# One Trainium2 core: attention regrouped from four heads by 256 queries to eight heads by 128 queries a step

## The chip, the cores and the metric

The kernel runs on one core of one Trainium2 chip. The metric is device time in microseconds (us). Three runs of the kernel before gave 386.54, 388.35 and 394.02 us, median 388.35.

## The reference

One transformer layer over 4 batches of 256 tokens with 256 features. Attention: 32 heads of size 8, 256 queries against 256 context keys, with a rotary turn of queries and keys. Then a mixture of experts: 64 experts, the 8 best for each token, at most 128 tokens each. The core of it:

```
q = rope(layernorm(x) @ Wq); k, v = split(ctx @ Wkv); k = rope(k)
w = softmax(q @ k.T / sqrt(8))                  # per head: 256 x 256
x = x + tanh(g_xattn) * ((w @ v) @ Wout + bout)
probs = softmax(layernorm(x) @ router.T); top 8 of 64
h = silu(xe @ gate) * (xe @ up); ye = h @ down  # xe: the tokens of an expert
x = x + tanh(g_ffn) * sum_k topw[k] * ye[k]
```

All of it is in float32, but for the small bf16 products that count how many tokens chose an expert.

## The kernel before

The program is written by hand, engine by engine: each engine has its own list of instructions in a fixed order, and semaphores tie them together. Nothing is reordered by a planner.

**Attention steps.** ITEMS = 32 items: item n is batch n // 8 and a group of four heads (n % 8), for 256 queries. Each passes through a chain. `logits` (L537) multiplies queries by keys, two heads in each of two 32-row strips of the PE array, one half step for each 128 queries. `row_max` (L848, DVE) takes the negated maximum of every row and writes it into the padded query buffer `qp`. The job `TT` (L479 to L489) turns that buffer, for two items at a time, into `qq` by way of PSUM and an ACT copy (L699). `shifted` (L550) forms the product again, transposed and with the maximum subtracted, in two halves; both write the one buffer `psST`. `expo` (L717, ACT) takes the exponential of a half. `pv` (L565) multiplies by the values, four heads in four 32-column strips. `evac_ot` (L721, ACT) and `ot` (L574, PE) turn the result, and `norm` (L857 and L859, DVE) divides by the sum.

**Order within a step.** PE, in step n (L577 to L594): `logits(n, 0)`, `shifted(n-3, 0)`, `pv(n-4)`, the first jobs, `logits(n, 1)`, `shifted(n-3, 1)`, `ot(n-4)`, the second jobs. DVE (L996 to L1005): `row_max(n, 0)`, small work, `row_max(n, 1)`, `norm(n-4)`, small work. ACT (L733 to L748): `expo` half 0, `evac_ot`, first jobs, `expo` half 1, second jobs. Jobs are the projections and transposes: `ctxT`, `kv0`, `kv1` and `KK` for keys and values, `xnT`, `q` and `QQ` for queries, `attnT`, `wout`, `ynT`, `logit` and `rank` for the output projection and the router. All of them, `TT` too, pass through one PSUM bank, `psX`, in one order (`USES`).

**Router.** After a batch, the small work on DVE runs through the parts r0 to r3 (residual and statistics, L865), y (second norm), c0 to c4 (choice of the experts, L894), i0, i1, w0, p0 to p4 (places, L938). GpSimd (POOL) takes a root (L1148), weighs the rows, and writes 256 tokens with 16 indirect DMAs (L1174) to `slots` in HBM. POOL also rotates q and k (L352 to L358). The order on POOL is L1195 to L1218.

**Experts.** When all scatters have landed (SP waits at L416), SP loads the slots of an expert, PE, ACT and DVE do its three products (L620 on), and POOL scatters its rows to `terms`. Then the eight terms of each token are read and added (L1060 on).

## Time and profile before

| what | value |
|---|---|
| median of three runs | 388.35 us |
| the profiled execution | 388.92 us |
| its span in the trace | 387.1 us |
| granted TensorE clock, mean | 0.876 |
| PE busy | 293.7 us (76%) |
| DVE busy | 205.4 us (53%) |
| POOL busy | 182.9 us (47%) |
| ACT busy | 169.4 us (44%) |

The time outside the span is 388.92 - 387.1 = 1.8 us. PE is the TensorE matmuls and PEld its weight loads, which run beside them. Shares are means over the stages: first inputs, 32 attention steps, the last tokens' router, 64 experts, the sum of the terms. Each float32 matmul leaves two records (and two weight loads) in the trace, each transpose one. A row of a timeline gives its start and its length in us, the engine, the line, the operation, the tile written and read, and in brackets how long the engine stood idle before it and what ended that.

### The profile page before, as it was taken

The page shows a single profiled execution, that of the slowest core. Times are in us where ns is not written, and L with a number is a line of the kernel's source. Part 1 is how long each engine was busy: PE and PEld are TensorE (multiplying, and loading weights), DVE is VectorE, ACT ScalarE, POOL GpSimd, SP SyncE. Part 2 cuts the span into 40 slices and gives each one's busy share as a digit, 9 for nine tenths or more (in the row PEclk, how much of TensorE's full clock was granted, in tenths as well). Part 3 has the DMA queues.
Part 4 walks back from the last instruction along what each step waited for, and adds up shares of the span by engine and source line. Part 5 has one row for each costly group of instructions (what it writes and reads, how often), then busy time and mean ns, then how long its engine had stood idle before and what let it go on. Part 6 is the DMA issues. An engine that isn't in the chain of part 4 may idle for free. (4 is left out here: it accounts for less than half of the span.)

```text
span 387.1 us, 7113 instructions
## 1 busy us (share of the span) xinstructions
PE 293.7 (76%) x2206; PEld 203.3 (53%) x2206; DVE 205.4 (53%) x513; ACT 169.4 (44%) x342; POOL 182.9 (47%) x214
## 2 busy tenths in 40 slices
PE   3759999999999899999996320039999999994000
PEld 1324455655666465655554220029999999993000
DVE  4434655544867766774733240015656656662497
ACT  2430666566567656666464030004545554553000
POOL 6580450043304374724277777703666666676000
PEclk9965999999999999999999655558999999998555
DMA  7999999999700011402043339779899777732995
GB/s 208 378 401 386 290 215 219 265 385 384 259 31 2 19 64 63 154 31 83 22 150 115 122 125 318 252 235 377 310 352 349 247 231 230 224 113 95 356 425 196
DMA packets 54158, 83.99 MB, mean 217 GB/s; under 512 B 5730, under 2 KB 48075, under 8 KB 53104
## 3 DMA queue, kind: packets, MB, share of 16 engines
q1 hardware_dynamic: 46960, 64.44, 52.4%
q0 software_dynamic: 7168, 19.17, 13.2%
q8 instruction: 16, 0.26, 0.3%
q14 instruction: 14, 0.11, 0.1%
HBM read 42.41 MB, written 42.99 MB: 221 GB/s over the span
## 5 line engine op out<-in xcount | busy, mean ns | idle before, releaser
L848 DVE TENSOR_REDUCE qp<-psS 128x4 f32<-128x1024 f32 x64 | 78.3, 1224 | 64.2 <-PE psS L537 64.0
L717 ACT ACTIVATE probs<-psST 128x1024 f32<-128x1024 f32 x64 | 65.7, 1026 | 51.1 <-PE psST L550 51.1
L1223 POOL DMA_INDIRECT terms<-ye,xe x64 | 62.2, 973 | 41.8 <-issue 39.2
L537 PE MATMUL psS<-kbd,qq 32*128 32x512 f32 x256 | 75.3, 669 | 2.3 <-ACT kbd L704 2.3
L1174 POOL DMA_INDIRECT slots<-rows,idx x64 | 63.0, 985 | 28.2 <-issue 23.4
L550 PE MATMUL psST<-qq,kbd 32*128 32x256 f32 x512 | 72.4, 399 | 1.2 <-ACT probs L717 0.9
L636 PE MATMUL psS<-wgu,xeT 128*128 (+1 forms) x256 | 54.3, 336 | 0.1
L550 PEld LDWEIGHTS psST<-qq,kbd 32*128 32x128 f32 x512 | 44.8, 184 | 13.5 <-issue 5.9
L629 PE MATMUL psS<-identf,xe 128*128 128x128 f32 x128 | 25.8, 285 | 29.9 <-DMA xe<-slots 29.9
L1029 DVE COPY xeT<-psS 128x256 f32<-128x256 f32 x64 | 27.2, 424 | 30.2 <-PE psS L629 28.3
L636 PEld LDWEIGHTS psS<-wgu,xeT 128*128 128x128 f32 x256 | 42.0, 198 | 0.5 <-DVE xeT L1029 0.5
L629 PEld LDWEIGHTS psS<-identf,xe 128*128 128x128 f32 x128 | 24.6, 196 | 33.6 <-issue 30.3
L776 ACT ACTIVATE sg<-psS 128x96 f32<-128x96 f32 x64 | 16.1, 251 | 56.1 <-PE psS L636 56.1
L782 ACT ACTIVATE ye<-psST,xe 128x256 f32<-128x256 f32 x64 | 30.4, 475 | 22.0 <-PE psST L648 21.4
L648 PE MATMUL psST<-wd,hT 96*128 (+1 forms) x128 | 38.2, 381 | 0.0
L565 PE MATMUL psO<-probs,vaug 128*32 128x256 f32 x512 | 34.3, 385 | 1.7 <-DVE attn L859 0.9
L1034 DVE TENSOR_TENSOR hsb<-psS,sg 128x96 f32<-128x96 f32 x64 | 16.5, 258 | 35.1 <-ACT sg L776 35.1
L537 PEld LDWEIGHTS psS<-kbd,qq 32*128 32x128 f32 x256 | 20.3, 191 | 19.5 <-issue 15.5
L1067 DVE TENSOR_TENSOR fin<-fin 128x1024 f32<-128x1024 f32 (+2 forms) x24 | 18.1, 777 | 12.0 <-DMA fin<-terms 10.6
L565 PEld LDWEIGHTS psO<-probs,vaug 128*32 128x32 f32 x512 | 13.4, 109 | 17.7 <-issue 11.3
L648 PEld LDWEIGHTS psST<-wd,hT 96*128 96x128 f32 x128 | 19.3, 191 | 2.5 <-DVE hT L1039 0.2
L352 POOL TENSOR_TENSOR rt<-qsb,cosT 128x512 f32<-128x512 f32 x3 | 3.8, 1276 | 28.9 <-ACT qsb L686 28.9
(150 smaller groups left out, 359.7 us busy)
## 6 DMA issues: line engine op xcount, KB each, us to landing
slots<-zrow SPq DMA_DIRECT2D x1, 12288.0 KB, 37.3
xe<-slots SPq DMA_DIRECT2D x64, 192.0 KB, 3.4
wgu<-in_L_ffn_gate_up_proj SPq DMA_DIRECT2D x24, 384.0 KB
terms<-zrow SPq DMA_DIRECT2D x8, 1024.0 KB, 10.7
fin<-terms SPq DMA_DIRECT2D x8, 1024.0 KB, 11.9
wd<-in_L_ffn_down_proj SPq DMA_DIRECT2D x4, 1536.0 KB, 24.2
wgu<-in_L_ffn_gate_up_proj SPq DMA_DIRECT2D x2, 1536.0 KB, 13.8
slots<-rows,idx POOLq DMA_INDIRECT x64
```

What stands on the lines that cost most here:

```text
L537: pe.matmul(psS[t][:, i * 2 * N:(i + 1) * 2 * N], qq[mine, o % 2, N + t * P:N + (t + 1) * P], kbd[mine, o % 4, :, :].rearrange("p h k -> p ...
L550: ins = pe.matmul(psST[:, here:here + N], kbd[mine, o % 4, h, kc * P:(kc + 1) * P], qq[mine, o % 2, 0:N], start=True, stop=True)
L565: last = pe.matmul(psO[32 * j:32 * j + 32, 0:N], vaug[:, b % 2, kc, (4 * g + j) * VCOLS:(4 * g + j + 1) * VCOLS], probs[:, n % 2, here:her ...
L629: last = pe.transpose(bank_xT[par][:, c * C:(c + 1) * C], xe[:, r, c:D:DC], identf[:])
L636: last = pe.matmul(bank_gu[par][:, 0:I2], xeT[:, par, c * C:(c + 1) * C], wgu[:, e, c * I2:(c + 1) * I2], start=(c == 0), stop=(c == DC - 1))
L648: pe.matmul(bank_y[par][:, 0:D], hT[0:I, par, :], wd[0:I, e, :], start=True, stop=True).then_inc(y_full, 1)
L717: act.activation(probs[:, n % 2, h * 4 * N:(h + 1) * 4 * N], psST[:], ACT.Exp, scale=SCALE).then_inc(exp_done, 1)
L782: act.activation(ye[:, r % YES, :], bank_y[r % 2][:, 0:D], ACT.Copy, scale=xe[:, r, bass.ds(D + e, 1)]).then_inc(ye_ready, 1)
L848: dve.tensor_reduce(qp[:, b % 2, t, :].rearrange("p (h r) -> p h r", r=HROWS)[:, 4 * g:4 * g + 4, HD], psS[t][:].rearrange("p (h k) -> p h ...
L1029: dve.tensor_copy(xeT[:, par, :], bank_xT[par][:, 0:DC * C]).then_inc(xeT_ready, 1)
L1174: pool.indirect_dma_start(out=slots, out_offset=bass.IndirectOffsetOnAxis(ap=idx[:, e % 2, t, n:n + 1], axis=0), in_=rows[:, e % 2, t, :], ...
L1223: pool.indirect_dma_start(out=terms, out_offset=bass.IndirectOffsetOnAxis(ap=xe[:, e % RING, ID + e:ID + e + 1].bitcast(U32), axis=0), in_ ...
```

## The change

An item is now eight heads for 128 queries: OCTS = 4 items make a unit (a tile of 128 tokens), UNITS = 8 units make the whole. A step has as many `logits` matmuls as before, 512 columns wide each. `shifted` and `pv` have twice as many matmuls, 128 columns wide where there were 256. `pv` puts two heads into one 32-column strip: the values lie in 48 columns for two heads with zeros between them, and the second head accumulates onto the first. `ot` is one transpose where there were two. `TT` is a job of every step: it turns the maxima of item n-1 and the bare queries of item n+2, in the upper half of the bank `psO`, which `pv` and `ot` also use. Because of the shared bank, `norm` waits for the `TT` of its step, and the ACT copy of `TT` waits for `norm`. `shifted` runs two steps behind `logits` and `pv` three, where they ran three and four. A step's halves are now heads 0 to 3 and 4 to 7, and the first half of `shifted` is p = 1, so that it lies in other row strips than `logits` of p = 0. The jobs of the router are made for a tile of 128 tokens each, with new places in the steps, and 8 indirect DMAs follow for each tile. The wait for `psX` is split in two counters (jobs that ACT empties, jobs that DVE empties). At the start, first jobs use the banks that the steps don't use yet, and all four `KK` of batch 0 come before step 0.

Below is the core of the diff; "..." marks what is left out, removed lines too but for the first.

```
-VCOLS = 32
+PCOLS = 48
+KRING = 6
 PAIR = 2
-AHEAD_ST = 3
-AHEAD_PV = 4
+AHEAD_ST = 2
...
+        STEPS = ITEMS + 4
+        BY_DVE = ("wout", "logit", "rank")
+        def place_of(n):
+            return n // G, n // OCTS % TB, n % OCTS, n // OCTS
...
         def first_jobs(n):
             b, g = divmod(n, G)
+            jobs = []
+            if g == 0 and b >= 1:
+                jobs.append(("attnT", 2 * b - 2))
+            if g == 0 and b + 1 < B:
+                jobs.append(("ctxT", b + 1))
             if g == 1 and b + 1 < B:
...
+                jobs.append(("xnT", b + 1))
+            if g == 2 and 1 <= b < B:
+                jobs.append(("KK", OCTS * b + 3))
+            if g in (3, 4) and b + 1 < B:
+                jobs.append(("kv0" if g == 3 else "kv1", b + 1))
             if g == 5 and 1 <= b < B:
...
+                jobs.append(("attnT", 2 * b - 1))
+            return jobs
         def second_jobs(n):
             b, g = divmod(n, G)
...
+            even, odd = 2 * b - 2, 2 * b - 1
+            if g == 0:
+                return [("logit", odd - 2)] if b >= 2 else []
+            if g == 1:
+                return ([("rank", odd - 2)] if b >= 2 else []) + ([("wout", even)] if b >= 1 else [])
+            if g == 2 and b + 1 < B:
                 return [("q", b + 1)]
...
+            if (g == 3 and 1 <= b < B) or n == ITEMS + 2:
+                return [("ynT", even)]
+            if (g == 4 and 1 <= b < B) or n == ITEMS + 3:
+                return [("logit", even)]
             if g == 5 and 1 <= b < B:
...
+                return [("rank", even), ("wout", odd)]
+            following = [("KK", OCTS * (b + 1) + o) for o in ((0, 1) if g == 6 else (2,))] if g in (6, 7) and b + 1 < B else []
+            return ([("ynT", odd)] if g == 7 and 1 <= b < B else []) + following
+        START = [("ctxT", 0), ("kv0", 0), ("kv1", 0), ("xnT", 0), ("q", 0), ("QQ", 0)] + [("KK", o) for o in range(OCTS)]
+        END = [("attnT", UNITS - 1), ("wout", UNITS - 1), ("rank", UNITS - 2), ("ynT", UNITS - 1), ("logit", UNITS - 1),
+               ("rank", UNITS - 1)]
...
+        first_homes = {("kv0", 0): "S0a", ("kv1", 0): "S0b", ("xnT", 0): "S1a", ("q", 0): "S1b", ("KK", 0): "STa",
+                 ("KK", 1): "STb", ("KK", 2): "S0a", ("KK", 3): "S0b"}
...
+            spot = first_homes.get(group[0], "O" if group[0][0] == "TT" else "X")
+            start = N if group[0][0] == "TT" else 0
...
+            for u in range(UNITS - 2):
+                sp.wait_ge(scattered[u % 2], 16 * TOPK * (u // 2 + 1))
...
                 elif name == "TT":
...
+                    if 0 <= b - 1 < ITEMS:
+                        mb, mt, mo, mu = place_of(b - 1)
+                        pe.wait_ge(max_done, 2 * b)
+                        last = pe.transpose(to[:, 0:P], qp[:, mb % 2, mt, mo * P:(mo + 1) * P], identf[:])
+                    if b + 2 < ITEMS:
+                        nb, nt, no, nu = place_of(b + 2)
+                        pe.wait_ge(q_rot, nb + 1)
...
+            def logits(n, p):
+                b, t, o, u = place_of(n)
+                octet = OCTS * b + o
+                if n == 0 and p == 0:
+                    taken_away(("KK", 3))
+                if p == 0:
+                    taken_away(("TT", n - 2) if n > 1 else ("QQ", 0))
+                    taken_away(("KK", octet))
+                need(pe, max_done, 2 * n + p - 1)
                 for i in range(PAIR):
...
+                    mine = quad_rows(p, i)
+                    pe.matmul(psS[p][:, i * 2 * N:(i + 1) * 2 * N], qq[mine, 2 + n % 2, :],
+                              kbd[mine, octet % KRING, :, :].rearrange("p h k -> p (h k)"), start=True,
+                              stop=True).then_inc(s_full, 1)
+            def shifted(n, p):
+                b, t, o, u = place_of(n)
+                slot = (OCTS * b + o) % KRING
+                if p == 1:
+                    taken_away(("TT", n + 1))
+                need(pe, exp_done, 2 * n + 1 - p)
+                for h in range(2):
+                    for kc in range(TB):
+                        for i in range(PAIR):
+                            mine = quad_rows(p, i)
+                            here = i * 2 * N + h * N + kc * P
+                            ins = pe.matmul(psST[:, here:here + P], kbd[mine, slot, h, kc * P:(kc + 1) * P],
+                                            qq[mine, n % 2, :], start=True, stop=True)
+                            if h == 1 and kc == TB - 1:
+                                ins.then_inc(st_full, 1)
             def pv(n):
...
+                b, t, o, u = place_of(n)
                 pe.wait_ge(exp_done, 2 * n + 2)
                 need(pe, normed, n)
...
+                if n + AHEAD_PV - 1 <= ITEMS:
+                    taken_away(("TT", n + AHEAD_PV - 1))
+                if n % G == 0:
                     pe.wait_ge(v_ready, TB * (b + 1))
...
+                for h in range(2):
+                    for kc in range(TB):
+                        for r in range(4):
+                            here = r * 2 * N + h * N + kc * P
+                            cols = (4 * o + r) * PCOLS + HROWS * h
+                            last = pe.matmul(psO[32 * r:32 * r + 32, 0:P], vaug[:, b % 2, kc, cols:cols + 32],
+                                             probs[:, n % 2, here:here + P], start=(h == 0 and kc == 0),
+                                             stop=(h == 1 and kc == TB - 1))
                 last.then_inc(pv_done, 1)
             def ot(n):
                 pe.wait_ge(ot_ready, n + 1)
...
+                pe.transpose(ps_ot, otsb[:, n % 2, :], identf[:]).then_inc(ot_turned, 1)
             def step(n):
                 new, mid, old = item(n, 0), item(n, AHEAD_ST), item(n, AHEAD_PV)
                 if new is not None:
                     logits(new, 0)
                 if mid is not None:
...
+                    shifted(mid, 1)
                 if old is not None:
                     pv(old)
                 for job in first_jobs(n):
...
                 if new is not None:
                     logits(new, 1)
                 if mid is not None:
...
+                    shifted(mid, 0)
                 if old is not None:
                     ot(old)
+                if n <= ITEMS:
+                    do("TT", n)
                 for job in second_jobs(n):
                     do(*job)
...
+                    need(act, normed, b - AHEAD_PV + 1)
...
+            def expo(n, p):
+                half = 2 * n + 1 - p
+                act.wait_ge(st_full, 2 * (half + 1))
+                if p == 1:
                     need(act, pv_done, n - 1)
...
+                act.activation(probs[:, n % 2, p * 4 * N:(p + 1) * 4 * N], psST[:], ACT.Exp, scale=SCALE).then_inc(exp_done, 1)
...
             def norm(n):
...
+                b, t, o, u = place_of(n)
+                heads = ps_ot.rearrange("p (j c) -> p j c", c=HROWS)
                 dve.wait_ge(ot_turned, n + 1)
...
+                if n + AHEAD_PV <= ITEMS:
+                    dve.wait_ge(x_full, use["TT", n + AHEAD_PV] + 1)
+                dve.reciprocal(rden[:], heads[:, :, DEN]).then_inc(rden_done, 1)
...
+            BESIDE = {(1, 1): ["r0"], (2, 0): ["r1", "r2", "r3"], (3, 0): ["y0"], (4, 1): ["c0", "c1"],
+                      (5, 0): ["c2", "c3", "c4"], (5, 1): ["p0", "p1"],
+                      (6, 1): ["i0", "i1", "w0", "w1", "p2", "p3", "p4"]}
+            BESIDE_LAST = {(1, 1): ["r0"], (2, 0): ["r1", "r2", "r3"], (2, 1): ["y0"], (3, 1): ["c0", "c1"]}
...
+                for u in range(UNITS - 1):
+                    table = BESIDE_LAST if u == UNITS - 2 else BESIDE
+                    work(u, table.get((n - OCTS * (u + 2), where), []))
...
+            final = UNITS - 1
+            work(final - 1, ["c2", "c3", "c4"])
+            work(final, ["r0", "r1", "r2", "r3"])
+            work(final - 1, ["p0", "p1", "i0", "i1", "w0", "w1", "p2", "p3", "p4"])
+            work(final, ["y0", "c0", "c1", "c2", "c3", "c4", "i0", "i1", "w0", "w1", "p0", "p1", "p2", "p3", "p4"])
...
+            def count(u):
+                hold(pool, x_full, use["rank", u] + 1)
+                pool.tensor_tensor(seen[:], seen[:], chosenb[:], ALU.add).then_inc(seen_done, 1)
+            def scatter(u, part):
+                pool.wait_ge(weighed, u + 1)
+                pool.wait_ge(ids_ready, u + 1)
+                hold(pool, idx_ready, u + 1)
+                for n in part:
+                    pool.indirect_dma_start(out=slots, out_offset=bass.IndirectOffsetOnAxis(ap=idx[:, u % 2, n:n + 1], axis=0),
+                                            in_=rows[:, u % 2, :], in_offset=None, bounds_check=E * C - 1,
+                                            oob_is_err=False).then_inc(scattered[u % 2], 16)
             def bias(b):
...
             for b in range(B):
+                even, odd, past = 2 * b - 2, 2 * b - 1, 2 * b - 3
+                if past >= 0:
+                    count(past)
+                if b >= 1:
+                    root(even)
+                if past >= 0:
+                    scatter(past, range(1))
                 if b + 1 < B:
                     if b >= 1:
                         clear_maxima(b + 1)
                     rotate(b + 1, "q")
...
+                    if past >= 0:
+                        scatter(past, range(1, 4))
                     rotate(b + 1, "k")
                     bias(b + 1)
+                    if past >= 0:
+                        scatter(past, range(4, TOPK))
+                elif past >= 0:
+                    scatter(past, range(1, TOPK))
                 if b >= 1:
...
+                    if b == 1:
+                        pool.wait_ge(slots_filled, 16)
+                    count(even)
+                    scatter(even, range(1))
+                    root(odd)
+                    scatter(even, range(1, TOPK))
+            count(UNITS - 3)
+            scatter(UNITS - 3, range(2))
+            root(UNITS - 2)
+            scatter(UNITS - 3, range(2, 6))
+            root(UNITS - 1)
+            scatter(UNITS - 3, range(6, TOPK))
+            for u in (UNITS - 2, UNITS - 1):
+                count(u)
+                scatter(u, range(TOPK))
```

## Rows read from the trace of the kernel before

**Rows 1.** Busy by stretch: PE, PEld, DVE, ACT, POOL; granted clock, DMA share, GB/s.
```profile
67.20:110.40 43.20, 42.77 (x398) 25.41 (x396) 24.44 (x43) 28.10 (x45) 10.50 (x11) 1.00 0.94 299
110.40:154.60 44.20, 42.82 (x411) 26.38 (x412) 30.96 (x65) 28.67 (x50) 19.89 (x23) 1.00 0.09 32
...
257.80:354.00 96.20, 94.90 (x576) 87.61 (x576) 55.73 (x192) 46.47 (x128) 60.30 (x62) 0.97 0.79 260
```

**Rows 2.** Timeline, start of each and its length, around steps 31 and 32.
```profile
190.65 1.07 PE L565 MATMUL psO<-probs,vaug 128*32 128x256 f32 x16
...
191.65 0.70 PE L537 MATMUL psS<-kbd,qq 32*128 32x512 f32 x2
...
192.85 1.23 DVE L848 TENSOR_REDUCE qp<-psS 128x4 f32<-128x1024 f32 x1 [0.83 <-PE psS L537]
...
193.05 1.03 ACT L717 ACTIVATE probs<-psST 128x1024 f32<-128x1024 f32 x1 [0.89 <-PE psST L550]
...
193.99 0.20 DVE L857 RECIPROCAL rden<-psO 128x8 f32<-128x8 f32 x1
...
194.12 1.13 PE L550 MATMUL psST<-qq,kbd 32*128 32x256 f32 x8 [0.31 <-ACT probs L717]
194.22 0.22 DVE L859 TENSOR_TENSOR attn<-psO,rden 128x64 f32<-128x64 f32 x1
...
195.19 1.07 PE L565 MATMUL psO<-probs,vaug 128*32 128x256 f32 x16
195.33 1.02 ACT L717 ACTIVATE probs<-psST 128x1024 f32<-128x1024 f32 x1 [0.78 <-PE psST L550]
```

**Rows 3.** Timeline of PE in step 15, with a job between `pv` and `logits`.
```profile
105.09 1.07 PE L565 MATMUL psO<-probs,vaug 128*32 128x256 f32 x16
...
106.10 0.66 PE L495 MATMUL psX<-identf,kp 128*128 128x128 f32 x4
...
106.68 0.70 PE L537 MATMUL psS<-kbd,qq 32*128 32x512 f32 x2
```

**Rows 4.** Timeline of loads and narrow matmuls; then L550's durations (ns min/median/max).
```profile
113.22 0.97 PEld L516 LDWEIGHTS psX<-wrT,xT 128*128 128x128 f32 x8
...
196.56 1.13 PE L550 MATMUL psST<-qq,kbd 32*128 32x256 f32 x8
...
L550 PE MATMUL psST<-qq,kbd x8: 374/374/478, 196.6 to 197.3; 32*128 32x256 f32 x8
```

**Rows 5.** Groups by line and shape, 60 to 180 us: busy us, mean ns.
```profile
L721 ACT COPY otsb<-psO 128x256 f32<-128x256 f32 x22 | 8.2, 371 | 1.0 <-PE psO L565 1.0
```

**Rows 6.** Timeline: the first `logits`, and the second `logits` of step 3.
```profile
25.66 3.78 PE L537 MATMUL psS<-kbd,qq 32*128 32x512 f32 x8 [1.75 <-ACT kbd L704]
...
42.82 1.13 PE L537 MATMUL psS<-kbd,qq 32*128 32x512 f32 x4
```

**Rows 7.** Timeline: small work on DVE and POOL, then the tail of the router.
```profile
203.10 0.46 DVE L926 TENSOR_TENSOR_SCAN cut<-chosen 128x64 f32<-128x64 f32 x2
...
206.25 0.17 DVE L962 TENSOR_SCALAR idx<-best 128x16 uint32<-128x16 f32 x1
...
208.67 1.01 POOL L1174 DMA_INDIRECT slots<-rows,idx  x1 [0.59 <-issue]
...
219.93 0.74 POOL L1148 TENSOR_TENSOR rstd<-mv,half_neg 128x2 f32<-128x2 f32 x1
...
230.50 0.38 DVE L962 TENSOR_SCALAR idx<-best 128x16 uint32<-128x16 f32 x1
...
232.14 1.01 POOL L1174 DMA_INDIRECT slots<-rows,idx  x1 [0.58 <-issue]
...
251.34 0.97 POOL L1174 DMA_INDIRECT slots<-rows,idx  x1 [0.30 <-issue]
```

**Rows 8.** The chain that ended last, by start and length: the experts' start.
```profile
251.34 3.93 DMA slots<-rows,idx
255.33 2.35 DMA xe<-slots
```

More of the change, by code:

```diff
@@ new lines, in flamingo @@
+        START = [("ctxT", 0), ("kv0", 0), ("kv1", 0), ("xnT", 0), ("q", 0), ("QQ", 0)] + [("KK", o) for o in range(OCTS)]
+        END = [("attnT", UNITS - 1), ("wout", UNITS - 1), ("rank", UNITS - 2), ("ynT", UNITS - 1), ("logit", UNITS - 1),
+               ("rank", UNITS - 1)]
+        WIDTH = {"xnT": 2 * N, "q": 2 * N, "kv0": 2 * N, "kv1": 2 * N, "logit": E, "rank": E}
+        in_turn = [[job] for job in START]
+        for n in range(STEPS):
+            in_turn += [first_jobs(n), [("TT", n)] if n <= ITEMS else [], second_jobs(n)]
@@ new lines, in flamingo @@
+        home, after, freed, filled, group_in, counts = {}, {}, {}, {}, {}, {"act": 0, "dve": 0}
+        for group in in_turn:
+            spot = first_homes.get(group[0], "O" if group[0][0] == "TT" else "X")
+            start = N if group[0][0] == "TT" else 0
+            for job in group:
+                width = WIDTH.get(job[0], N)
+                home[job], after[job] = banks[spot][:, start:start + width], group_in.get(spot, [])
+                filled[job] = use[group[-1]] + 1
+                start += width
+                by = "dve" if job[0] in BY_DVE else "act"
+                counts[by] += 1
+                freed[job] = (xd_free if by == "dve" else xa_free, counts[by])
+            assert start <= 2 * N and len({job[0] in BY_DVE for job in group}) == 1
+            group_in[spot] = group
@@ L451, in _, with taken_away @@
             pe.wait_ge(consts, 1)
+            def taken_away(job):
+                pe.wait_ge(*freed[job])
             def do(name, b):
-                need(pe, psx_free, use[name, b])
+                to = home[name, b]
+                for job in after[name, b][-1:]:
+                    taken_away(job)
                 if name == "xnT":
@@ L502, in do @@
                 elif name == "wout":
-                    for t in range(TB):
-                        for c in range(DC):
-                            last = pe.matmul(psX[:, t * D:(t + 1) * D], attnT[:, c, t * P:(t + 1) * P],
-                                             wout[:, c * D:(c + 1) * D], start=(c == 0), stop=(c == DC - 1))
+                    taken_away(("attnT", b))
+                    for c in range(DC):
+                        last = pe.matmul(to[:, 0:D], attnT[:, c, :], wout[:, c * D:(c + 1) * D], start=(c == 0),
+                                         stop=(c == DC - 1))
@@ L609, in _ @@
             do("QQ", 0)
-            do("KK", 0)
+            for o in range(OCTS):
+                do("KK", o)
             pe.wait_ge(wrT_ready, 1)
@@ L710, in _ @@
-            BY_DVE = ("wout", "logit", "rank")
-            def expo(n, h):
-                act.wait_ge(st_full, 2 * (2 * n + h + 1))
-                if h == 0:
+                    for h in range(2):
+                        last = act.activation(kbd[:, b % KRING, h, :], frm, ACT.Copy, scale=parity[:, h:h + 1])
+                elif name == "attnT":
+                    last = act.copy(attnT[:].rearrange("p c n -> p (c n)"), frm)
+                last.then_inc(xa_free, 1)
+            def expo(n, p):
+                half = 2 * n + 1 - p
+                act.wait_ge(st_full, 2 * (half + 1))
+                if p == 1:
```

518 lines of the change are left out of this document (189 added, 329 removed).

## The prediction

> **What bounds the kernel now.** I read the page first (PE 76% busy, nothing else over 53%), then the busy times by stretch, the timeline of single steps, and the timeline of the tail. Batches 1 and 2 of attention, eight steps each, take 43.2 and 44.2 us, 5.4 to 5.5 us a step, with PE busy in 42.8 of each at the full clock [rows 1]. The reader should see there that PE sets the pace, but that "busy" contains drains: eight steps of two halves (1.07 each), `pv` (1.00), two transposes (0.22) and a change of shape (0.15) are 28 us, first jobs about 4.7, second jobs about 6.9, in sum 40, so some 4 us of a batch are waits already. Inside a step the pattern is `logits` and a half of `shifted` together, `pv`, jobs, then the other halves. The second bound is the pair `shifted` and `expo`, since both halves share `psST`: from a half's start to its exponential is 195.33 - 194.12 = 1.21 us, the exponential takes 1.02, and PE goes on 0.04 after it (193.05 + 1.03 to 194.12): 2.27 us a half, 4.54 a step [rows 2]. DVE is not the bound, but its order matters below. After attention the tail belongs to POOL: scatters at (251.34 - 232.14) / 15 = 1.28 us each, two bursts of 16 with a root and a wait between, until 251.34 [rows 7]; the landing of the last and the first load follow it [rows 8]. From there to the end nothing in the code is changed.
>
> **Matmuls that become narrower.** Eight records of 256 columns in two row strips are busy 1.13 us, the last 0.37 of it its own latency [rows 4]. The 0.76 left is a first uncovered load and three streams; eight loads of 128 columns in 0.97 us are (0.97 - 0.19) / 7 = 0.11 each, so the streams are (0.76 - 0.11) / 3 = 0.216. A 128-column record then streams in 0.108 against a load of 0.11: eight in a strip take 0.88 where four took 0.86, if the load goes on beside the stream as it does now. I take 0.03 us for a half of `shifted`. For `pv` the loads are 32 columns wide, a quarter, and hide: nothing; if that cover failed, 8 x 0.03 = 0.2 us a step. The bounds for `shifted` are zero and loads fully in the open, 8 x 0.1 = 0.8 us; I take the near one, since loads of the same width hide now. The second transpose of `ot` goes (0.1 us), and the stored copy of `ot` is half as wide; neither is on the path I come to. `TT` and `KK` have the same transposes in total. More but smaller ACT copies cost ACT some 0.1 us a step, and ACT stands idle half the time.
>
> **The wait that the change adds.** Walk step n from the start of `logits(n, 1)`. It is followed by `row_max` after 192.85 - 191.65 = 1.20 us. DVE runs in order, and `norm` stands behind that `row_max`: it ends 194.22 + 0.22 - 192.85 = 1.59 us after its start [rows 2]. In the kernel before, only the next `pv` but one job waited for it. Now the copy of `TT(n)` on ACT waits for it: hand-over 0.04, copy 0.37 (the shape is that of today's `evac_ot` [rows 5]), hand-over 0.04. `shifted(n-1, 1)` of the next step is therefore released at 3.24. PE could have been there at about 1.07 + 0.33 (three transposes) + 0.15 + the second jobs; those are 1.73 us at most (`q`), mostly under 1.0, so they and `logits(n+1, 0)` hide in the wait, and `shifted` runs after them. Behind the waiting `shifted` everything on PE is queued: `pv`, the first jobs, `logits(n+1, 1)`, and with that the next `row_max`. So the loop closes: `shifted` 195.19 - 194.12 = 1.07 plus 0.03, `pv` 191.65 - 190.65 = 1.00 [rows 2]. The period is 1.20 + 1.59 + 0.45 + 1.10 + 1.00 = 5.34 us, plus the first jobs, which lie in it uncovered.
>
> First jobs: four transposes cost (106.68 - 105.09) - 1.00 = 0.59 us with the change of array shape [rows 3]; two about 0.35; a `kv` is two streams of 512, 0.87 + 0.12 = 1.0. Batches 1 and 2 have 0.59 (`attnT`, `ctxT`), 0.59 (`xnT`), 0.35 (`KK`), 2.0 (`kv`), 0.35 (`attnT`) = 3.9 each, batch 3 three pairs, 1.05, steps 4 to 7 one `kv`, 1.0: together 9.8.
>
> DVE's small work lies between `norm` and the next `row_max` and has over 2 us of room. One place hasn't: the root of an odd tile stands on POOL behind the first scatter of the even one, whose places are ready only after `norm` of the step before. The double-width parts from i0 to p4 took 206.42 - 203.10 = 3.3 us, waits for ACT included [rows 7]; for one tile I estimate 1.9. Then 0.6 to the scatter, 1.0 for it, 0.74 for the root: 2.8 + 1.9 + 2.3 = 7.0 after `logits(n, 1)`, plus y's 0.4, where the next `row_max(, 1)` is due at 5.34 + 1.20 = 6.54: 0.9 late, in three batches 2.7.
>
> From the second `logits` of step 3 to that of step 31 are 28 periods: 28 x 5.34 + 9.8 + 2.7 = 162.0, against 191.65 - 42.82 = 148.8 now [rows 2, 6]: **+13.2 us**. This has error: 0.2 us a step is 5.6.
>
> **The start.** Freed banks let `kv1` and `q` go some 0.8 us earlier, `QQ` is half; four `KK` need four more ACT copies. I estimate `logits` starting 1.2 before 25.66 [rows 6]. But `shifted` and `pv` of the first items now come before the second `logits` of step 3 and cost about 3.3 there, at the low clock in part: **+2.1** (0 to +4). The step saved for this appears in the tail.
>
> **The tail.** I count from `logits(31, 1)`. Then `shifted` of items 30 and 31, four halves at 2.27 plus two copies, and the last `pv` end at about 14, the last `norm` at 15.2. The places of tile 5 come 1.9 later, 17.1; the first scatter at 17.7. From there 24 scatters are queued where 32 were (208.67 to 251.34, with 232.14 as the restart [rows 7]). 23 x 1.28 = 29.4; the root of tile 6 adds 0.9; the root of tile 7 waits for `wout` of tile 7, which PE has queued behind `logit` of tile 6, itself behind that root: POOL idle 2.4 plus 1.0; two counts with restarts 1.7. The last scatter starts at 53.1, against 251.34 - 191.65 = 59.7: **-6.6** (-3 to -10). POOL is still the bound there: tile 7's places are ready near 38, long before its turn at 43. SP's loads of late weights wait for tile 5's scatters, near 36, against 231 - 192 = 39 now, and still end before the last scatter. The clock of the experts I leave: granted 0.97 over them [rows 1].
>
> **Sum.** 388.9 + 13.2 + 2.1 - 6.6 = **397.6 us**, made against the profiled 388.9, which is 0.6 over the median of the runs.
>
> **Rivals.** *The loop isn't closed by `norm`* (faster). If `row_max` and `norm` were no longer ahead of the copy, so that it starts less than 2.5 us after `logits(n, 1)`, the exponentials would set the pace: 4.54 + 0.41 = 4.95 a step, 138.6 for 28, with 2.7 and about 3 for uncovered jobs 144.3: -4.5, and the time 388.9 - 4.5 + 2.1 - 6.6 = 380. For it speaks that PE's own work would allow even less: the 40 us of a batch above, less eight transposes. Against it the order of DVE, which the change leaves, and the 1.14 us by which `norm` follows the start of `row_max` [rows 2]. Chance 0.18.
>
> *Loads don't hide behind 128-column streams* (much slower). Each half of `shifted` is then 0.8 longer. One half lies in the loop, the other delays the exponential that the copy stands behind, past 3.05: 28 x 0.8 = 22 and more: 420. The Trainium skill, "TensorE: Matmul & The Clock Gate", section on packing small matmuls, says that a weight load overlaps with running matmuls only where the row strip differs, which speaks against this change; another section there allows a load into the background buffer. By the first, four records of 256 columns would now take 4 x (0.216 + 0.11) = 1.30 us in a strip; the trace has 0.11 + 4 x 0.216 = 0.97, so it does not hold for these. Whether loads just as long as their stream hide fully, no row shows. Chance 0.10.
>
> *The forecast case* has 0.72: attention slower, tail shorter. Its own range is 389 to 408. About a third of it, where the stall is absent and the tail gives 9, is within 2%.
>
> **Chances.** 2% is about what a measurement tells from no change, 380.6 to 396.1 around the median. Slower: 0.45 of the forecast case and 0.10, 0.55. Faster: 0.13 of the first rival. Within: 0.27 and 0.05, 0.32. The range 383 to 408 takes in the forecast case and a part of the first rival, and leaves the loads out.
>
> **What would show it.** Right: the idle time before `shifted` is ended by the ACT copy of `qq`, and that copy's own idle time by the DVE `norm`; steps of 5.3 us without first jobs and 6.3 with a `kv`; a batch at 46 to 48 us; 24 scatters after the last item, the last about 53 us after the last second `logits`. Wrong: batches of 42 us or less, with the copy starting before `norm` ends or right behind the exponential; or a half of `shifted` over 1.5 us. What would break the sum is a `norm` that begins earlier than behind `row_max(n, 1)`, or a shorter hand-over than I took.

## The result, and the profile after

The changed kernel takes **412.4 us** (median of four runs, 410.3 to 416.7) against 388.8 for the kernel before: a ratio of 1.057, 95% interval 1.051 to 1.062, slower. A second set of runs of it gave 415.1 (410.0 to 416.6), 1.060 [1.050, 1.069]. 397.6 was forecast, 383 to 408 the range: the sign was right, the size was not. Ratios and intervals, here and below, leave out executions over 1.5% above the fastest of their kernel, medians don't. The execution whose trace is read below took 416.7 us (span 414.8), 4 above the median. The terms below are those of its span, and root_first, which has the same start and the same loop and whose traced execution lies at its median, is set beside it.

First the page: busy time of TensorE and its granted clock in 40 slices of 10.4 us, and the DMA queue that carries instructions.

```profile
PE 318.1 (77%) x3194; PEld 243.6 (59%) x3194; DVE 218.0 (53%) x569; ACT 169.9 (41%) x367; POOL 180.4 (43%) x212
...
PEclk9655899989998999999997555555999999999555
DMA  7999999999403012230403012987899877742795
...
q8 instruction: 24, 0.39, 0.4%
```

PE has 3194 matmul records where it had 2206, in 318.1 us where it was 293.7. But two things stand in the clock line that had no term in the forecast: digits below 9 inside attention, and a half clock (5) from about 223 us on, with 17 us of attention to go. The next view, busy time by stretch (PE, PEld, DVE, ACT, POOL, then granted clock, DMA share, GB/s), puts numbers to it.

```profile
48.20:78.50 30.30, 27.19 (x391) 18.86 (x390) 14.23 (x21) 16.74 (x30) 7.04 (x7) 1.00 1.12 201
78.50:86.30 7.80, 7.20 (x80) 5.06 (x79) 3.02 (x5) 3.33 (x6) 0.00 (x0) 0.78 1.08 366
86.30:121.70 35.40, 34.82 (x487) 25.33 (x486) 23.37 (x50) 21.23 (x40) 10.60 (x12) 1.00 0.66 228
121.70:130.30 8.60, 7.79 (x87) 5.44 (x83) 3.65 (x7) 4.13 (x9) 6.74 (x7) 0.82 0.31 115
130.30:217.30 87.00, 84.42 (x1203) 62.09 (x1202) 61.77 (x148) 50.19 (x95) 38.24 (x43) 1.00 0.17 63
217.30:241.00 23.70, 19.80 (x205) 15.33 (x200) 7.22 (x30) 8.05 (x17) 8.76 (x10) 0.61 0.18 65
```

[rows 1] had 1.00 over two whole batches. Here the 7.8 us from 78.5 and the 8.6 from 121.7 have 0.78 and 0.82, and the last steps 0.61. The kernel before had 1.00 in its last steps:

```profile
191.60:209.20 17.60, 15.47 (x155) 9.43 (x151) 7.46 (x33) 10.68 (x21) 13.37 (x17) 1.00 0.37 136
```

The marks that the forecast's sum used, in the traces of all kernels: the second `logits` of step 3 and of step 31, and then, counted from that last one, the start of the last `norm` and of the last scatter.

| kernel | step 3 | step 31 | 28 periods | last norm | last scatter | span |
|---|---|---|---|---|---|---|
| before | 42.8 | 191.7 | 148.8 | +18.7 | +59.7 | 387.1 |
| after | 48.2 | 217.3 | 169.1 | +22.5 | +59.9 | 414.8 |
| depth34 | 43.1 | 196.2 | 153.1 | +27.1 | +56.2 | 390.4 |
| norm_first | 47.4 | 203.7 | 156.3 | +22.8 | +60.3 | 402.9 |
| root_first | 47.2 | 213.4 | 166.2 | +22.8 | +56.2 | 406.8 |
| norm_root | 47.5 | 203.6 | 156.1 | +22.8 | +56.2 | 397.3 |
| warm_ladder | 47.6 | 215.4 | 167.8 | +19.6 | +60.0 | 412.9 |
| warm_root | 46.6 | 214.4 | 167.9 | +18.2 | +51.4 | 403.0 |
| depth34_root | 43.3 | 195.4 | 152.2 | +23.1 | +50.8 | 383.6 |
| quiet34 | 43.4 | 197.8 | 154.5 | +27.1 | +56.2 | 389.9 |
| spread34_root | 42.8 | 196.9 | 154.1 | +22.9 | +52.0 | 385.4 |
| spread_norm_root | 47.5 | 203.0 | 155.5 | +22.2 | +55.7 | 395.1 |

After against before in the two spans, 27.7 us in all: +5.4 up to step 3 (forecast +2.1), +20.3 in the 28 periods (+13.2), +0.2 from step 31 to the last scatter (-6.6), +1.8 from there to the end (137.6 against 135.8; forecast 0). In root_first the first two are +4.3 and +17.4.

**One period, by its rows.** The timeline of a step at the full clock with no first job:

```profile
189.94 0.70 PE L568 MATMUL psS<-kbd,qq 32*128 32x512 f32 x2
...
191.15 1.23 DVE L896 TENSOR_REDUCE qp<-psS 128x4 f32<-128x1024 f32 x1 [0.97 <-PE psS L568]
...
192.52 0.22 DVE L909 TENSOR_TENSOR attn<-psO,rden 128x64 f32<-128x64 f32 x1
192.83 0.37 ACT L749 COPY qq<-psO 128x256 f32<-128x256 f32 x1 [0.48 <-DVE attn L909]
193.25 1.16 PE L584 MATMUL psST<-qq,kbd 32*128 32x128 f32 x16 [0.60 <-ACT qq L749]
194.34 1.08 PE L603 MATMUL psO<-probs,vaug 128*32 128x128 f32 x32
...
195.35 0.70 PE L568 MATMUL psS<-kbd,qq 32*128 32x512 f32 x2
```

This is the predicted loop. `logits` to `row_max` 1.21, `row_max` and `norm` 192.74 - 191.15 = 1.59, hand-overs and copy 0.51, `shifted` 1.09, `pv` 1.01: 5.41 us (5.34 forecast). The brackets name it: the copy of `qq` waited for the DVE's `attn`, `shifted` for the copy. Nine of the 28 periods are 5.41 or 5.42; the others have first jobs in them, the root of an odd tile, or a stretch at the half clock.

How much PE waited, from 43 to 217 us (the waits view: in total, times, longest), for after, then for norm_first and depth34, whose steps 31 lie 13 and 21 us before the end of that stretch:

```profile
PE psST L584 <- ACT qq L749: 5.2, 13, 0.7
PE psX L544 <- DVE rows L936: 1.0, 2, 0.7
PE psO L603 <- issue: 0.8, 1, 0.8
```

```profile
PE psX L544 <- DVE rows L936: 4.9, 3, 1.8
...
PE psST L584 <- ACT qq L749: 0.3, 1, 0.3
```

```profile
PE psST L584 <- issue: 2.1, 1, 2.1
PE psX L544 <- DVE rows L936: 2.0, 3, 1.0
PE psO L603 <- issue: 1.8, 1, 1.8
```

The reader should see that 5.2 us of waits go with a loss of 16 (169.1 against 153.1). "Busy" counts the latency of the last record of a row (0.37 us in [rows 4]), so a wait that begins behind it shows only its last part. That the rest of the loop's slack lies there is argued, not measured.

**The last steps** at the half clock, after:

```profile
221.39 1.16 PE L584 MATMUL psST<-qq,kbd 32*128 32x128 f32 x16 [1.29 <-ACT qq L746]
222.48 1.78 PE L603 MATMUL psO<-probs,vaug 128*32 128x128 f32 x32
...
224.82 2.08 PE L584 MATMUL psST<-qq,kbd 32*128 32x128 f32 x16
...
236.76 1.94 PE L603 MATMUL psO<-probs,vaug 128*32 128x128 f32 x32
```

`shifted` takes 2.08 where it took 1.16 and `pv` 1.94 where it took 1.08: the lower level, 1.2 GHz. PE had stood idle for 0.55 and then 1.29 us within the 4 us before it fell, in the middle of the `pv` of 222.48.

### The profile page after: what moved, and what is told of

It is laid out like the page before. It is cut to its first block and busy times, and to the rows that moved or that the text cites. A ratio compares the mean times of both kernels' runs of the same rounds, so it can differ in the third digit from the quotient of the medians.

```text
span 414.8 us, 9405 instructions
## 1 busy us (share of the span) xinstructions
PE 318.1 (77%) x3194; PEld 243.6 (59%) x3194; DVE 218.0 (53%) x569; ACT 169.9 (41%) x367; POOL 180.4 (43%) x212
## 5 line engine op out<-in xcount | busy, mean ns | idle before, releaser
L584 PE MATMUL psST<-qq,kbd 32*128 32x128 f32 x1024 | 79.8, 296 | 7.4 <-ACT qq L749 5.2
L584 PEld LDWEIGHTS psST<-qq,kbd 32*128 32x128 f32 x1024 | 66.7, 198 | 28.6 <-ACT qq L749 23.6
L568 PE MATMUL psS<-kbd,qq 32*128 32x512 f32 x256 | 77.9, 687 | 2.0 <-ACT kbd L753 2.0
L603 PE MATMUL psO<-probs,vaug 128*32 128x128 f32 x1024 | 39.1, 298 | 0.8 <-issue 0.8
L1065 DVE COPY xeT<-psS 128x256 f32<-128x256 f32 x64 | 27.2, 425 | 22.2 <-PE psS L669 20.1
L823 ACT ACTIVATE sg<-psS 128x96 f32<-128x96 f32 x64 | 16.0, 250 | 47.2 <-PE psS L676 47.1
L603 PEld LDWEIGHTS psO<-probs,vaug 128*32 128x32 f32 x1024 | 28.9, 118 | 6.1 <-issue 2.4
L1185 POOL TENSOR_TENSOR rstd<-mv,half_neg 128x1 f32<-128x1 f32 x8 | 4.6, 579 | 42.4 <-DVE mv L931 42.3
```

Of the source, the lines that this page charges most:

```text
L568: pe.matmul(psS[p][:, i * 2 * N:(i + 1) * 2 * N], qq[mine, 2 + n % 2, :], kbd[mine, octet % KRING, :, :].rearrange("p h k -> p (h k)"), st ...
L584: ins = pe.matmul(psST[:, here:here + P], kbd[mine, slot, h, kc * P:(kc + 1) * P], qq[mine, n % 2, :], start=True, stop=True)
L603: last = pe.matmul(psO[32 * r:32 * r + 32, 0:P], vaug[:, b % 2, kc, cols:cols + 32], probs[:, n % 2, here:here + P], start=(h == 0 and kc ...
L1065: dve.tensor_copy(xeT[:, par, :], bank_xT[par][:, 0:DC * C]).then_inc(xeT_ready, 1)
```

## The experiments

**after_again**, the changed kernel once more.

> The changed kernel unchanged, for its time beside the variants and for a second trace. Theory A, a closed loop: norm of the step behind the second row_max, the ACT copy of TT behind norm, shifted and everything after it on PE behind that copy, gives a period of 5.41 us in steps without first jobs, as in the first trace, whatever the clock. Theory B, on top of it: PE waits long enough in that loop for its granted clock to fall, and the half-clock stretches (in the first trace one near 42, one near 84, one near 128 and from about 223 us on) cost the rest, some 12 us. Under B the second trace has stretches of granted clock at half again, mainly in the steps after the last logits, and its time is 410 to 413. Under A alone the clock stays at full through the 32 steps and the time is about 400.

415.1 us, ratio 1.060: the last steps are at half clock again, as theory B said, and the time is above its 410 to 413. The two traces agree to 0.5 us in every column of the table. A step is here counted from its second `logits` to the next one. The half clock visits single steps, not always the same: in the first trace steps 8 (7.84 us) and 15 (8.61), in the second steps 5 (7.75) and 15 (8.64); root_first, with the same loop, had 6.09 in step 8 and 7.24 in step 15, but 6.75 in step 5 for the 5.73 of the first trace. In the first trace the rows in which the clock fell, or before which it fell, are these:

```profile
81.80 1.77 PE L584 MATMUL psST<-qq,kbd 32*128 32x128 f32 x16 [0.60 <-ACT qq L749]
...
124.34 0.48 PE L544 MATMUL psX<-identf,rows 128*128 128x128 f32 x2 [0.69 <-DVE rows L936]
```

It isn't the closed loop alone that brings it: norm_first, whose loop is open, has 8.80 us in step 15, part of it at half clock.

**depth34**: the distances of before, all else of the change kept.

```
-AHEAD_ST = 2
-AHEAD_PV = 3
+AHEAD_ST = 3
+AHEAD_PV = 4
```

> Only the two depths are put back: shifted runs three steps behind logits and pv four. All else is the changed kernel: eight heads by 128 queries, 128-column matmuls, TT in every step. Theory (closed loop): shifted no longer waits for the copy of the step before; only pv does, so the loop is 1.20 + 1.59 + 0.45 + 1.00 = 4.24 us and PE sets the pace again, 5.0 to 5.3 us a step on average: 28 periods of about 147 where the changed kernel has 169, and the clock stays at full. The pipeline is one step longer at the end, +4. Time 390 to 395. Rival (the narrow matmuls, twice as many instructions and weight loads, are what costs): the steps stay at 5.4 and more, and the time is 412 to 416.

394.6 us, 1.010 [0.998, 1.022]. So tiles, narrower matmuls and `TT` in each step cost between nothing and two per cent, and the one step of distance costs 18 us. The time is as expected, the 28 periods (153.1) are not 147, and the clock did not stay at full throughout: two stalls on issue and one stretch at half clock lie between 59 and 73 us. The loop is open here: its short periods are 4.65 to 4.85 us, and the wait for `qq` at L584 is gone from the view above.

**norm_first**: DVE takes the old item's `norm` before the new item's second `row_max`; distances two and three.

```
-                if new is not None:
-                    row_max(new, 1)
                 if old is not None:
                     norm(old)
+                if new is not None:
+                    row_max(new, 1)
```

> Depths as in the changed kernel; on DVE norm of a step is put ahead of its second row_max, not behind it. Theory (closed loop through row_max and norm): norm ends about 2.05 us after the second logits where it ended at 2.8, the copy at 2.5, so the period is 4.6 plus first jobs and the exponentials (4.95) set the pace of steps without jobs: 0.4 us a step less, 11 in all, and less idle time on PE, so fewer stretches at half clock. Time 397 to 402. Rival (order on DVE is without effect, since shifted waits for the exponential or PE is the bound): 410 to 413.

402.0 us, 1.030 [1.024, 1.037], and the 28 periods fall from 169.1 to 156.3. Nothing but the order of `row_max` and `norm` on DVE was changed, so the `row_max` ahead of `norm` accounts for 10.4 us of the median. The short periods are 4.84 and 5.03 us. What PE now waits for is DVE's `rows` (4.9 us, 3.2 of it within the 28 periods).

**root_first**: behind the loop, POOL takes the root of tile 6 before the scatters of tile 5.

```
-            scatter(UNITS - 3, range(2))
             root(UNITS - 2)
-            scatter(UNITS - 3, range(2, 6))
+            scatter(UNITS - 3, range(6))
             root(UNITS - 1)
```

> Only the order on POOL after the last item: the root of tile 6 ahead of the first scatters of tile 5, not behind two of them, and the root of tile 7 behind six of them. Theory: in the tail the chain runs root 6, y0, ynT, logit 6, then attnT 7 behind it on PE, so it starts 3.9 us earlier; the scatters then follow each other with no gap: the last one starts 3 to 4.5 us earlier after the last row_max. Time 408 to 409.5. Rival (the tail is set by the places of tile 5 and 24 scatters alone, whatever the roots): under 1 us.

408.7 us, 1.049 [1.042, 1.056]. Step 31 to the last scatter 56.2 instead of 59.9. The first scatter of the burst and the last, after and then root_first:

```profile
242.60 0.99 POOL L1198 DMA_INDIRECT slots<-rows,idx  x1 [7.18 <-DVE idx L994]
...
277.25 0.97 POOL L1198 DMA_INDIRECT slots<-rows,idx  x1 [0.30 <-issue]
```

```profile
238.94 1.04 POOL L1198 DMA_INDIRECT slots<-rows,idx  x1 [2.28 <-DVE idx L994]
...
269.60 0.97 POOL L1198 DMA_INDIRECT slots<-rows,idx  x1 [0.30 <-issue]
```

The burst of 24 takes 34.7 us in after, where 35.4 was forecast, and 30.7 here. What had failed was its start: 25.3 us after the last second `logits`, not 17.7.

**norm_root**: both orders.

> The changed kernel with both small orders changed: norm ahead of the second row_max on VectorE, and the last root ahead of the scatters on GpSimd. Singly they gave -10.4 and -3.7 of 412.4. If the two losses are independent (one in the loop, one behind it): 397 to 400. If the ladder's half clock swallows the earlier root: 401 to 403.

398.7 us, 1.025 [1.018, 1.032]: as expected if the two losses are independent. Still 4 us over depth34 alone.

**warm_ladder**: matmuls that nobody reads, in the form of `logits`, in the steps behind the last logits and before each job behind the loop.

```
+            def filler():
+                for p in range(2):
+                    for i in range(PAIR):
+                        pe.matmul(psS[p][:, i * 2 * N:(i + 1) * 2 * N], qq[...], kbd[...], start=True, stop=True)
...
+                if n >= ITEMS:
+                    filler()
```

> The changed kernel with idle matmuls on TensorE behind its last logits: from step 32 on each half step, and each of the jobs after the loop, is preceded by four matmuls of the logits' form whose result nobody reads. Theory 'the ladder is longer than reckoned because the granted clock fell to half at about 223 us': the granted clock now stays at 1.00 through the ladder (217 to 240 us), the last norm lands about 17 us after the last logits and not 22.7, the tail is 3 to 6 us shorter, in all 406 to 410. Rival 'the ladder is long because its chain is': the clock rises, the last norm stays 22 to 26 us behind the last logits (the added matmuls lengthen it), in all 412 to 416. If the clock stays at 0.50 the added matmuls cost about 6 us, 416 to 420, and the question is open.

414.8 us, 1.065 [1.059, 1.072]: no gain, a miss. The edit also makes PE wait for the last `row_max` before its first filler. The clock did stay up in the last steps and the last norm came at +19.6 instead of +22.5, but the last scatter at +60.0: behind the last norm the fillers, of four matmuls each, were on the path and gave it back:

```profile
241.85 3.76 PE L618 MATMUL psS<-kbd,qq 32*128 32x512 f32 x16
```

These 3.76 us, two fillers in a row, stand between the transposes of tile 6's rows and its router logits. The experiment had put in too much to price the clock.

**warm_root**: root_first with a filler of half the size (two matmuls), only in steps 32 to 34.

> root_first (distances two and three, the last root ahead of the scatters) with a light filler on TensorE: two matmuls of the logits' form ahead of each half step of 32 to 34 that has work, none behind the loop. root_first had its last norm 22.8 us and its last scatter 56.2 us behind the last second logits, at a granted clock of 0.5. Theory 'the ladder's excess over the reckoned 15.2 is the half clock': clock 1.00 up to the last norm, which lands 15.5 to 18.5 us behind, and the last scatter 50 to 53 behind: 403 to 406 in all. Rival 'the ladder's waits were under-reckoned': clock 1.00 and the last norm at 19 or later, 406 to 409.

407.1 us, 1.046 [1.041, 1.051]; root_first had 1.049, so the times don't part them, and 407.1 lies in the range of the rival. The trace parts them. Stretches of it, in the columns of above, and its burst:

```profile
217.00:225.00 8.00, 7.44 (x96) 5.20 (x97) 2.32 (x11) 3.47 (x7) 6.15 (x7) 1.00 0.40 149
225.00:232.00 7.00, 6.86 (x106) 4.36 (x104) 2.38 (x11) 3.08 (x7) 0.30 (x1) 1.00 0.09 32
```

```profile
235.37 1.04 POOL L1212 DMA_INDIRECT slots<-rows,idx  x1 [2.69 <-DVE idx L1008]
...
265.83 0.98 POOL L1212 DMA_INDIRECT slots<-rows,idx  x1 [0.30 <-issue]
```

At a granted clock of 1.00 the last norm comes at +18.2 instead of +22.8 and the last scatter at +51.4 instead of +56.2, although five fillers of 1.0 to 1.1 us lie in the same steps, and so does the wait for the last `row_max`. By these two traces the half clock had cost the end of attention at least 4.6 us: only the added matmuls and that wait differ, both can only lengthen the steps at a given clock, and with them the clock doesn't fall there.

**depth34_root**: depth34 and root_first together.

> The changed kernel at the old distances (shifted three steps behind, products four) and with the last root ahead of the last tile's scatters on GpSimd. Theory 'what is left of the tail's loss is the root behind the scatters': depth34 measured 394.6, root_first gained 3.7 on the changed kernel; here a gain of 0 to 4, since at the old distances the scatters start 56.2 us after the last second logits already: 390.5 to 394.5. Rival 'at the old distances the root is no longer what the last tile waits for': 394 to 396, the last scatter start unmoved.

390.8 us, median of ten runs that lie at 385.5 to 388.1 and at 393.4 to 395.7, against 390.3 of before beside it; the ratio is 0.993 [0.988, 0.997]. The last scatter comes at +50.8 instead of +56.2.

**quiet34**: depth34, with SP's loads of weights and its zeroing of `terms` held back.

```
+            sp.wait_ge(pv_done, 10)
             for i in range(4):
                 n = E // 4
```

> depth34 with the loads of the down weights, the gate and up weights and the zeroing of the terms held back on SP until ten products are done (about 95 us; they were issued in the first 20 us). Theory 'the stalls of TensorE on issue (2.1 us at 59 and 1.8 us at 71 in depth34) are its instruction stream, whose 16 KB parcel came late behind saturated DMA engines': no such stall between 50 and 90 us, P2(3) to P2(31) falls from 153.1 to 149 to 151, and a stall may appear where the DMAs are full now, 95 to 165 us. Rival 'they belong to the code at that place': they stay at steps 4 and 7, 153 again. Time 390 to 395 by the first, 394 to 396 by the second.

391.9 us, 1.006 [1.002, 1.009]; depth34's interval reaches from 0.998 to 1.022, so the medians don't part the two, and the traces have to. depth34 had two places where PE stood still with nothing to wait for:

```profile
61.59 0.75 PE L584 MATMUL psST<-qq,kbd 32*128 32x128 f32 x5 [2.13 <-issue]
...
72.93 0.84 PE L603 MATMUL psO<-probs,vaug 128*32 128x128 f32 x18 [1.83 <-issue]
```

Both are in the middle of a row of like matmuls, L584 and L603. The DMA queues in the microsecond 58 to 59 (the busy share of the 16 engines in tenths; queue: packets, MB, share):

```profile
DMA  8996999979979989989489999997996986999889
...
q1 hardware_dynamic: 209, 0.21, 110.2%
q8 instruction: 1, 0.02, 8.4%
```

A parcel of 16 KB on the instruction queue starts at 58.8 us, the next at 70.0, and the stalls end 2.8 and 3.0 us behind their starts; q8 has 24 such parcels in the changed kernel and 16 in the one before. With SP held back, the stretch where both stalls were reads:

```profile
50.00:80.00 30.00, 30.00 (x466) 22.83 (x464) 18.08 (x28) 19.43 (x34) 5.37 (x5) 1.00 0.01 2
```

DMA share 0.01, PE busy for all 30 us, no stall. The parcel of 58.8 us starts at 54.3 here, 4.5 us earlier, and steps 6 and 7 take 4.68 and 6.17 us where depth34 had 8.25 and 7.76. In its place one came at 119, where the DMAs were full now, 2.6 us behind the parcel of 116.7:

```profile
119.30 0.60 PE L604 MATMUL psO<-probs,vaug 128*32 128x128 f32 x10 [1.39 <-issue]
```

The stalls move with the full DMA engines and not with the code, as the theory of the late instruction stream has it. Its forecast of 149 to 151 us for the 28 periods doesn't: 154.5, since the scatters of tiles in the loop now landed late (one step of 11.2 us, in which DVE waited 5.26 us for `slots`).

**spread34_root**: depth34_root with the same loads paced.

```
             for i in range(4):
                 n = E // 4
+                sp.wait_ge(pv_done, 3 + 2 * i)
...
             for t in range(NT):
+                sp.wait_ge(pv_done, 12 + 2 * t)
```

> depth34_root with SP's loads paced: the four loads of the down weights at products 3, 5, 7 and 9, the gate and up weights behind them, the eight pieces of zeroing of the terms at products 12 to 26. Theory 'TensorE's instruction stream came late behind full DMA engines between 50 and 75 us, and quiet34 lost its gain since its full stretch (95 to 165 us) held back the tiles' scatters': no stall on issue over 0.5 us, no step over 7 us, P2(3) to P2(31) 146 to 149 against 152.2, in all 381 to 385 against 385.5 to 391 of depth34_root. Rival 'the loads in the loop delay the scatters anyway': 152 or more, no gain.

**385.3 us** (382.9 to 387.3) against 390.7, 0.986 [0.981, 0.992]: the lowest median of all, 1.4% below the kernel before. But the steps show less than expected, 154.1 us for the 28 periods and not 146 to 149, and two stalls are left. One of 2.0 us ends at 104 (a parcel started at 101.6, DMAs full). One of 0.84 us ends at 68.7: its parcel started at 66.0, at the end of a full stretch, and from 67 on the DMA engines were idle, so PE stood because the parcel had started late, and not because DMAs were busy during the stall. Five of depth34_root's ten runs lie at 385.5 to 388.1, so the pacing isn't shown to have gained anything over it.

**spread_norm_root**: the same pacing at distances two and three.

> norm_root (distances two and three, both small orders changed) with the same pacing of SP's loads. norm_root had 156.1 us for the 28 periods and 397.3 in its profile, with about 1.5 us of stalls on issue and some half clock between 60 and 80 us. By the theory of the late instruction stream 395 to 398, 28 periods 153 to 155; if pacing does nothing at these distances 398 to 400.

398.8 us, 1.024 [1.015, 1.033], as norm_root's 1.025. PE had no stall on issue any more, step 6 fell from 6.5 to 5.0 us, and step 23 took 8.1 for 6.6. The median shows no gain, as the rival had it.

## Why the prediction was right or wrong

In the two spans 19.0 us are missing from the forecast: 3.3 in the start, 7.1 in the 28 periods, 6.8 in the tail, 1.8 behind it. The added wait was right. The step that failed is the cost of TensorE's work at the full clock in stages where the clock was at half: above all in the tail (at least 4.6 us), then in single steps of the loop (3.1), and in the start. Only the start's price allowed for the low clock, "in part".

**The change's wait: right, and nearly to size.** Each part of the period came as reckoned, 5.41 against 5.34: the 0.07 is the hand-overs, 0.51 with the copy where 0.45 was taken, and it is worth 2.0 us over 28 periods. A `kv` adds 1.06 to a period (6.47), 1.0 was taken. norm_first and depth34 each open the loop in another way and each take the wait away.

**The 28 periods: +20.3 and not +13.2.** Of the 7.1 us missing, 2.0 are the hand-overs, 3.1 are steps 8 and 15, which the half clock stretched against root_first's trace, and 0.8 the stall on issue at 71 us; the odd tiles' root gives 0.8 back (below). The remaining 2.0 lie among the steps with first jobs and are not broken down. Here too the clock is the largest part: [rows 1] had 1.00 for attention, and the forecast kept it. How much of it comes from the waits of the closed loop is not shown, as norm_first has such a step too. In root_first the miss of the 28 periods is 4.2 us and not 7.1.

**The root of the odd tile: right in place and kind.** DVE waits for POOL's root in the middle of a batch, as said:

```profile
123.09 0.59 POOL L1185 TENSOR_TENSOR rstd<-mv,half_neg 128x1 f32<-128x1 f32 x1
...
123.72 0.47 DVE L936 TENSOR_SCALAR rows<-xall,mv,rstd 128x256 f32<-128x256 f32 x1 [1.87 <-POOL rstd L1185]
```

Three times 0.9 us was reckoned. Steps 15 and 23 have it; by root_first's trace, where the clock stays up there, they take 7.24 and 6.54 us, against 6.06 and 5.85 of steps with the same first jobs and no root: 1.2 and 0.7. The third comes behind the second `logits` of step 31 and not in this sum, so 1.9 stand where 2.7 were taken.

**The start: +5.4 and not +2.1.** The first `logits` came 1.3 us earlier (24.4), as reckoned. That agreement is in part luck: depth34 and quiet34, with the same start up to there, began at 23.2 and 24.9. The work that moved in front of the second `logits` of step 3 was named, but its price of 3.3 had the low clock only in part. The rows:

```profile
38.87 2.08 PE L584 MATMUL psST<-qq,kbd 32*128 32x128 f32 x16
...
41.35 3.62 PE L507 MATMUL psX<-wq,xT 128*128 128x256 f32 x8
...
46.13 1.08 PE L603 MATMUL psO<-probs,vaug 128*32 128x128 f32 x32
47.14 1.13 PE L512 MATMUL psX<-wkv,ctxT 128*128 128x512 f32 x2
48.20 0.70 PE L568 MATMUL psS<-kbd,qq 32*128 32x512 f32 x2
```

`shifted` at 38.9 is at 2.08, and the `logits` before it are at half clock too; the upper level comes only near 45, where the kernel before had it from 38.7 on. root_first has it about 2 us earlier than after: its `q` took less than the 3.62 us above, and its step 3 came 1.0 earlier.

```profile
41.30 2.76 PE L507 MATMUL psX<-wq,xT 128*128 128x256 f32 x8
```

The fence before shows one more thing that the term left out: a `kv` of 1.06 us stands ahead of the mark, where the kernel before had four transposes. From the first `logits` to the mark after takes 23.8 us, depth34 19.9 and the kernel before 17.2, so about 4 us belong to the distance. Why the clock rises 6 us later is open.

**The tail: +0.2 and not -6.6.** The term has two parts, and one failed. From the first scatter of the burst to the last: 34.7 against 35.4, right, with POOL idle and then the root of tile 7 as told. From the last second `logits` to that first scatter: 25.3 against 17.7. The steps behind the last logits were costed at the full clock; they had 0.61 over their 23.7 us, and the last `norm`, reckoned at 15.2, came at 22.5 (18.2 in warm_root). The kernel before had kept 1.00 there, and that was carried over. warm_root against root_first puts at least 4.6 of the 7.6 down to the clock: the last scatter at +51.4 for +56.2, both behind the better POOL order. That order is worth 3.7 and was not part of the change; the forecast had its price in the burst (0.9 for the root of tile 6, 2.4 and 1.0 around that of tile 7), and took it as given.

**From the last scatter on: +1.8 and not 0.** The landing took 5.04 us (3.93 before, [rows 8]). 0.7 stays unexplained.

**The narrow matmuls: right.** A half of `shifted` alone takes 119.63 to 120.72 = 1.09 us and `pv` 1.01, as reckoned, and the rival with loads in the open (+0.8 a half) is refuted. By the Trainium skill, "TensorE: Matmul & The Clock Gate", section on packing small matmuls, a load overlaps with running matmuls only where the row strip differs. This case disagrees with it: sixteen records of 128 columns, eight in each of two strips, each with a load of its own strip, went through in 1.09 us, where the prediction's estimate with the loads in the open was 0.8 more.

**The other rival**, a loop not closed by `norm`, was reckoned at 380 and a chance of 0.18. norm_first and depth34 are that loop: short periods of 4.65 to 5.03 against the 4.95 of the rival. Yet norm_first took 402, with step 3 at 47.4, the last scatter at +60.3 and the same half clock in its last steps: the rival's own sum carried the same faulty terms.

## What to carry to other kernels

A step less of distance cost 18 us here, and 10 of them because an in-order engine had one instruction too many ahead of the one that releases the buffer; about 7 us (402.0 against 394.6) stayed when that order was mended. So walk the ring of waits through every engine's own order, and try both the swap and the depth. Do not carry a granted clock of 1.00 over from one version to the next without a second sum at the lower level, for the start and the last steps of a pipeline above all. And when matmuls get smaller and more, count the instructions: their stream shares the DMA engines with your loads.

## What the runs showed of the hardware that was not expected

**Half clock behind waits of about a microsecond or less.** In after the granted clock fell inside the loop behind idle times of 0.60 and 0.69 us (the rows at 81.80 and 124.34), and behind 0.55 and 1.29 us at its end, where it then stayed down. With matmuls that nobody reads in the last steps it stayed at 1.00 there (warm_root). Which waits bring it about is open: the same 0.60 us stands before `shifted` at 193.25, with the clock at 1.00 behind it.

**Instruction stream behind full DMA engines.** TensorE stood up to 2.1 us in the midst of like matmuls, until 2.5 to 3 us after a 16 KB parcel on the instruction queue had started, and in the stalls looked at above the DMA engines were full up to that start. The kernel before, with 16 parcels for 24, had no stall in the midst of like matmuls. The Trainium skill, "Runtime: NRT & Kernel Launch", section on instruction fetch mechanics, says that each engine's instructions are streamed in blocks of 16 KiB, 256 instructions, over its own DMA queue, and that the cost of a block is mostly hidden. The parcels agree in size (16384 bytes) and about in number: 6388 matmul records and loads are 25 blocks. That they stay hidden holds in these traces only while the DMA engines have room.
